# Moving the single value tiles of an attention kernel, and spreading the last statistics by TensorE

**Profile.** How to read it: one execution, slowest core, us unless ns; L and a number is a source line. 1 busy time by engine, 2 the same in 40 slices (tenths; PEclk the granted TensorE clock), 3 DMA queues, 4 the chain that set the end, 5 groups by cost and what they waited for, 6 DMA issues and landing times.

```text
span 4168.4 us, 62442 instructions
## 1 busy us (share of the span) xinstructions
PE 4102.8 (98%) x23200; PEld 2378.8 (57%) x23200; DVE 3305.4 (79%) x3333; ACT 2710.9 (65%) x4868; POOL 3842.7 (92%) x1865
## 2 busy tenths in 40 slices
PE   8999999999999999999999999999999999999996
PEld 5555555555555555555555555555555555555552
DVE  6777887887888788878878887888888788778874
ACT  4666666666666666666666666666666666666664
POOL 4999999999999999999999999999999999999996
PEclk8999999999999999999999999999999999999998
DMA  5323334333344233343332433333432324333321
GB/s 170 82 72 72 78 91 102 84 73 88 81 102 97 72 72 82 87 102 92 82 77 75 102 97 76 69 86 83 117 92 69 79 71 101 97 79 73 79 72 46
DMA packets 173198, 356.57 MB, mean 86 GB/s; under 512 B 32992, under 2 KB 72032, under 8 KB 172896
## 3 DMA queue, kind: packets, MB, share of 16 engines
q1 hardware_dynamic: 172896, 352.58, 34.6%
HBM read 77.21 MB, written 38.27 MB: 28 GB/s over the span
## 4 chain that ended last, share of the span: by engine, by line
PE 95%; ACT 3%; DVE 2%; issue 0%; DMA 0%; SPq 0%; POOLq 0%; ACTq 0%; POOL 0%; DVEq 0%
PE ps_s L674 25%; PE ps_o L702 23%; PE ps_m L689 22%; PE ps_x L767 8%; PE ps_x L748 5%; PE ps_x L778 3%; PE ps_x L726 3%; PE ps_x L732 3%; ACT probs L523 2%; PE ps_x L756 1%; DVE parts L560 1%; ACT parts L468 1%; DVE y L627 1%; PE ps_x L783 0%; DVE row_neg L643 0%
## 5 line engine op out<-in xcount | busy, mean ns | idle before, releaser
L523 ACT ACTIVATE probs<-ps_s 128x512 f32<-128x512 f32 x4096 | 2288.2, 598 | 1293.0 <-PE ps_s L674 1290.1
L446 POOL TENSOR_TENSOR sums<-sums,probs 128x1024 f32<-128x1024 f32 x1280 | 3040.7, 2415 | 46.3 <-ACT probs L523 42.8
L643 DVE TENSOR_REDUCE row_neg<-ps_m 128x1 f32<-128x1024 f32 x2048 | 2437.0, 1212 | 648.6 <-PE ps_m L689 645.3
L674 PE MATMUL ps_s<-q_stack,k_stack 98*128 98x512 f32 x4096 | 1571.0, 441 | 18.5 <-ACT probs L523 10.8
L674 PEld LDWEIGHTS ps_s<-q_stack,k_stack 98*128 98x128 f32 x4096 | 733.1, 188 | 718.9 <-issue 330.2
L689 PE MATMUL ps_m<-k_stack,q_stack 96*128 96x512 f32 x4096 | 1133.2, 398 | 2.8 <-DVE row_neg L643 2.8
L702 PE MATMUL ps_o<-probs,v 128*32 128x512 f32 x8192 | 990.3, 601 | 0.0
L446 POOL TENSOR_TENSOR sums<-probs 128x512 f32<-128x512 f32 x512 | 736.9, 1470 | 239.9 <-ACT probs L523 239.7
L689 PEld LDWEIGHTS ps_m<-k_stack,q_stack 96*128 96x128 f32 x4096 | 768.5, 190 | 188.1 <-DVE row_neg L643 32.1
L702 PEld LDWEIGHTS ps_o<-probs,v 128*32 128x32 f32 x8192 | 214.4, 109 | 450.6 <-issue 409.1
L748 PE MATMUL ps_x<-attn,wo 128*128 128x512 f32 x500 | 253.6, 598 | 0.8 <-DVE attn L595 0.8
(11 more groups left out here) (102 smaller groups left out, 2076.7 us busy)
## 6 DMA issues: line engine op xcount, KB each, us to landing
q_stack<-parts SPq DMA_DIRECT2D x256, 256.0 KB, 4.1
k_stack<-parts SPq DMA_DIRECT2D x256, 256.0 KB, 4.4
scratch<-in_x SPq DMA_DIRECT2D x32, 1024.0 KB, 5.0
q_stack<-parts SPq DMA_DIRECT2D x256, 128.0 KB, 4.4
k_stack<-parts SPq DMA_DIRECT2D x256, 128.0 KB, 4.0
y<-in_x SPq DMA_DIRECT2D x32, 1024.0 KB, 5.1
scratch<-stat_q SPq DMA_DIRECT2D x256, 128.0 KB, 2.7
out_y<-y SPq DMA_DIRECT2D x32, 1024.0 KB, 4.0
```

Source lines behind the costliest of these rows:

```text
L446: pool.tensor_tensor(acc, first, probs[:, u % PRING, cols], ALU.add).then_inc(summed, 1)
L523: act.activation(probs[:, u % PRING, j * HALF:(j + 1) * HALF], ps_s[:, j % 2, :], ACT.Exp, scale=SCALE).then_inc(exp_done, 1)
L643: dve.tensor_reduce(row_neg[:, step % 2, c:c + 1], ps_m[:, c % 2, :], mybir.AxisListType.X, ALU.max, negate=True).then_inc(chunk_maxed, 1)
L674: pe.matmul(ps_s[:, j % 2, :], k_stack[0:ROWS, s // 2, j, t * P:(t + 1) * P], q_stack[0:ROWS, s // 2, s % 2, j, :], start=True, stop=True) ...
```

**Starting point.**

- median of three executions: 4172.23 us
- profiled execution: its own time: 4170.19 us
- profiled execution: span: 4168.4 us
- TensorE (PE) busy: 4102.8 us, 98%
- GpSimd (POOL) busy: 3842.7 us, 92%
- VectorE (DVE) busy: 3305.4 us, 79%
- ScalarE (ACT) busy: 2710.9 us, 65%
- chain that ended last, by engine: PE 95%, ACT 3%, DVE 2%
- exponentials, L523: 4096 times, mean 598 ns
- copies of value tiles, L477, in the middle of the span: 128x512: 599 ns, 128x256: 378 ns

**Computes.**

```python
qkv = jnp.einsum('balc,adc->bald', xa, W_in) + b_in[None, :, None, :]
q, k, v = jnp.split(qkv, 3, axis=-1)               # then reshaped to (b, A, L, NH, dh)
scores = jnp.einsum('balhd,bamhd->bahlm', q * scale, k)
attn = jax.nn.softmax(scores, axis=-1)
o = jnp.einsum('bahlm,bamhd->balhd', attn, v).reshape(b, A, L, c)
o = jnp.einsum('balc,adc->bald', o, W_out) + b_out[None, :, None, :]
y = o + xa
mu = jnp.mean(y, axis=-1, keepdims=True)
var = jnp.mean((y - mu) ** 2, axis=-1, keepdims=True)
y = (y - mu) * jax.lax.rsqrt(var + EPS) * gamma + beta
```

**Patch.** The singles move from slots 6 and 22 to slots 12 and 20, and are now made in one piece, after the fourth score tile of the slot; slots 6 and 22 get doubles. In the last turn the mean and the reciprocal root no longer go through transfers: four matmuls of TensorE (contraction over 32 rows each, with weights of 1/32) put them into four PSUM ranges, and VectorE subtracts or multiplies with them in four pieces of 256 columns for each half of `y`. All other turns keep the transfers.

```diff
-    (5, END, "mean", 0, LAST), (6, END, "v", (0, 1), NEXT), (8, END, "qk", 0, NEXT),
-    (9, END, "rowsum", 0, CUR), (10, END, "qk", 1, NEXT), (12, END, "v", (1, 2), NEXT),
+    (5, END, "mean", 0, LAST), (6, END, "v", (0, 2), NEXT), (8, END, "qk", 0, NEXT),
+    (9, END, "rowsum", 0, CUR), (10, END, "qk", 1, NEXT), (12, END, "v", (2, 1), NEXT),
     (13, MID, "maxrow", 2, CUR), (13, END, "var", 0, LAST), (14, END, "qk", 2, NEXT), (16, END, "qk", 3, NEXT),
-    (17, END, "rowsum", 1, CUR), (18, END, "v", (3, 2), NEXT), (20, END, "v", (5, 2), NEXT),
-    (21, MID, "maxrow", 3, CUR), (22, END, "v", (7, 1), NEXT), (24, END, "qk", 4, NEXT),
+    (17, END, "rowsum", 1, CUR), (18, END, "v", (3, 2), NEXT), (20, END, "v", (5, 1), NEXT),
+    (21, MID, "maxrow", 3, CUR), (22, END, "v", (6, 2), NEXT), (24, END, "qk", 4, NEXT),
...
+        share_banks = (ps_m[:, 1, HALF:HALF + QUARTER], ps_s[:, 0, 0:QUARTER], ps_s[:, 1, 0:QUARTER], ps_o[:, 0:QUARTER])
...
-                if LAST in has:
+                if LAST in has and CUR in has:
                     sp.wait_ge(x_freed, turn.filled("mean", 0) + 1)
                     spread_stat()
...
+            pool.memset(share[:, :], 1.0 / DH).then_inc(const_made, 1)
...
+            def shared(m, op, done):
+
+                for j in range(4):
+                    part = y[:, m, j * QUARTER:(j + 1) * QUARTER]
+                    ins = dve.tensor_tensor(part, part, share_banks[j], op)
+                ins.then_inc(done, 1)
...
                     for m in CENTRE.get((u, place), ()):
+                        if turn.edge(PAIRS):
+                            dve.wait_ge(stat_shared, 1)
+                            shared(m, ALU.subtract, centred)
+                            continue
...
                     for m in RESCALE.get((u, place), ()):
+                        if turn.edge(PAIRS):
+                            dve.wait_ge(stat_shared, 2)
+                            shared(m, ALU.mult, y_scaled)
+                            continue
...
+                if kind == "v" and i[1] == 1:
+                    if part == 0:
+                        return
+                    part = 0
+                    whole = True
+                else:
+                    whole = False
...
-                    first, count = i
-                    kt, place = (first + part, part) if count == 2 else (first, 0)
-                    for t in range(CT) if count == 2 else (part,):
+                    kt, place = i[0] + part, part
+                    for t in range(CT):
...
+            def share_stat():
+                for j in range(4):
+                    rows = slice(DH * j, DH * (j + 1))
+                    ins = pe.matmul(share_banks[j], share[rows, :], stat_q[rows, :], start=True, stop=True,
+                                    tile_position=(DH * j, 0))
+                ins.then_inc(stat_shared, 1)
...
+                    if turn.edge(PAIRS) and u == CENTRE_SLOT:
+                        pe.wait_ge(x_freed, turn.filled("mean", 0) + 1)
+
+                        pe.wait_ge(o_normed, p.at(STEPS, 0))
+                        share_stat()
+                    if turn.edge(PAIRS) and u == SPREAD[0] + 1:
+                        pe.wait_ge(rstd_spread, PAIRS)
+                        pe.wait_ge(centred, CT * PAIRS)
+                        share_stat()
```

More of the change, by code:

```diff
@@ L89 @@
 SPREAD = (17, 2)
+CENTRE_SLOT = 7
 RESCALE, AFFINE = {(24, 2): (0,), (25, 2): (1,)}, {(25, 4): (0,), (27, 4): (1,)}
@@ L198, in build @@
         mean_w = sb("mean_w", [P, DH])
+        share = sb("share", [P, P])
         row_neg = sb("row_neg", [P, 2, CHUNKS])
@@ L253, in build @@
         stat_loaded = sem("stat_loaded")
+        stat_shared = sem("stat_shared")
         var_made = sem("var_made")
@@ L410, in _ @@
             pool.memset(eps[:, :], EPS).then_inc(const_made, 1)
-            pool.wait_ge(const_made, 4)
+            pool.memset(share[:, :], 1.0 / DH).then_inc(const_made, 1)
+            pool.wait_ge(const_made, 5)
             pool.memset(k_stack[QROWS:ROWS, :, :, :].bitcast(F32), 1.0).then_inc(const_made, 1)
@@ L661, in _ @@
             pe.wait_ge(const_loaded, 48)
-            pe.wait_ge(const_made, 5)
+            pe.wait_ge(const_made, 6)
             pe.wait_ge(w_lo_made, 1)
@@ L783, in fill @@
                     ins = pe.transpose(bank[0:CHUNKS, 0:P], row_neg[:, i % 2, :], ident[:, :])
-                if part == 1 or kind not in IN_PARTS:
+                if part == 1 or whole or kind not in IN_PARTS:
                     ins.then_inc(x_filled, 1)
```

**Predicted.** The prediction took TensorE to bound the full turns, except where ScalarE's exponentials set the pace. Its sum was 4172.2 - 9.3 (full turns) - 5.5 (last turn) = 4157.4 us, range 4151 to 4165 us.

**Outcome.** New time over old: 0.9962, so close to no change.

The changed kernel takes 4157.72 us (median of seven, 4154.21 to 4162.1) against 4172.99 us of the kernel before (4169.95 to 4176.22). The ratio is 0.9962, with a 95% interval of 0.9953 to 0.9971: faster by 0.38%. The profiled execution has a span of 4152.4 us and took 4154.21 us, 3.5 us under the median, so it flatters the change a little.

What follows compares the result with a forecast made beforehand.

Steps and rivals of the forecast that it cites:

- 5.5 us: Last turn: forecast gain from spreading by TensorE instead of transfers, 2 x (4.65 - 1.1 - 0.8), about 5.5 us.
- TensorE bounds the full turns, except where exponentials pace it: Full turns: TensorE sets the time, but ScalarE's exponentials do where TensorE has too little work between score tiles.
- one piece in place of two alters nothing: Single value tiles: making one in one piece would still leave two exponentials in a row, so its 0.33 us stays.
- the 0.33 us lost beside a single: Slots 22 and 23: 6.86 us against 6.53 us for their matmuls; the excess was to move along with the single.
- the 0.15 us beside the row maxima: Slots 20 and 21: about 0.15 us over their matmuls' 7.36 us, expected to vanish as the copy shrinks to 378 ns.
- the copy's 0.38 us would add itself to the paced stretch: Where exponentials pace TensorE: cost (0.38 - 0.15) x 62 = 14 us, less 5.5 us, about 4181 us; slower 0.04.
- 0.30 us a turn: Full turns: 2 x 0.15 us saved a turn beside the row maxima, over 31 turns about 9.3 us.
- 1.1 us for a spread by TensorE: Last turn: four small matmuls with their hand-over take about 1.1 us, against 4.65 us from first transfer to user.
- 0.8 us more of VectorE: Last turn: VectorE's two instructions of 1.18 us become eight of 0.4 us each, 0.8 us more a time.

**Why the prediction was right, and where its steps were not.**

The forecast was 4157.4 us; 4157.72 us was measured. The direction and the two sources of the gain were right. That the number fits to 0.3 us is partly luck: two errors in the middle turns cancelled, and the last turn gained 6.4 us where 5.5 us were forecast.

**The main cause.** TensorE waits less for ScalarE around the value tiles, and in the last turn TensorE spreads the two statistics in place of transfers. The first is worth 8 to 9 us over the 31 turns that make value tiles, the second 6.4 to 6.7 us. With the new slots and the single in one piece, and the transfers kept, the kernel took 4165.1 us; with the spreading by TensorE alone it took 4167.3 us; before, it took 4173.0 to 4174.0 us. In a middle turn TensorE's waits for ScalarE around the value tiles shrank by about 0.47 us, 0.24 us of that was lost again to a wait for VectorE, and 0.25 us was left (127.13 us a turn before, 126.88 us after; rounded).

**That TensorE bounds the full turns, except where exponentials pace it: right, but not complete.** TensorE's busy time did not change (4102.8 and 4102.4 us), and the time came out of waits behind ScalarE, whose share of the chain fell from 3% to 1%. VectorE bounds a place too, as told below.

**That one piece in place of two alters nothing: wrong.** The prediction let the 0.33 us lost beside a single move along with it. The runs show that one piece saves 0.12 us per single: slots 20 and 21 take 6.98 us with two pieces and 6.86 us with one, and the kernel 4161.8 against 4157.7 us. With the halves around the fourth score tile, that tile is finished only after ScalarE could have taken it, and the two last exponentials need 1.20 us. When third and fourth scores come together, the two need 1.09 us, as the second starts 0.49 us after the first, although each lasts 0.60 us. The Trainium skill, page "ScalarE: Activation LUTs", section "What ACT_TABLE_LOAD costs", has back-to-back instructions of this engine overlap by about 93 ns; the trace agrees roughly, with 0.11 us (2 x 0.60 - 1.09).

**That the 0.15 us beside the row maxima would vanish: right, but the reason given was not needed.** The prediction named the copy that shrinks from 599 to 378 ns. With a copy of 600 ns put back for the single, slots 20 and 21 stayed at 6.87 us and the kernel at 4157.2 us. The matmul work before the copy shrank too: six matmuls instead of twelve stand behind the third score tile, so that the copy can follow the exponential and the next exponentials are done before TensorE wants their banks. This alone is enough. Whether the shorter copy alone would have been enough is open; by an estimate from the trace of the kernel before, the exponentials would then have ended 0.14 us after the start of the third score tile of the next slot in place of 0.36 us, which is in time. The fear that the copy's 0.38 us would add itself to the paced stretch and cost 14 us did not come true, and even the copy of 0.60 us cost nothing there.

**That 0.30 us a turn would all reach the end: a missing term.** The slots 6, 7, 12, 13 and 20 to 23 gained 0.47 us, more than the forecast 0.30 us, but slots 24 to 27 grew from 16.20 to 16.44 us. From its first multiplication with the reciprocal root in slot 24 on, VectorE works there without an idle stretch (two such multiplications, two transposes, a reciprocal and a normalisation of the attention, beside the maxima), and at slot 27 TensorE waits for a bank that VectorE frees. With the two multiplications cut to a quarter of their columns, the rest left unscaled, the stretch took 16.20 us again and the kernel 4153.5 us. What made VectorE late is the first multiplication, which grew from 1.22 to 1.45 us: it ends 1.08 us after a GpSimd addition, and GpSimd's ten additions in a row take 23.6 us in both kernels, so what TensorE gains in slots 20 to 23 (0.24 us) GpSimd does not gain. In all seven kernels with full multiplications the stretch is 14.95 to 14.99 us plus this one multiplication, which takes 1.22 to 1.46 us. That GpSimd is the source is read from the traces; no run shortened its additions. The prediction never asked what stands next in the turn. Its two omissions, one piece and this wait, were each worth about 0.2 us a turn and cancelled.

**The last turn: right in kind, one term mis-sized.** Forecast were 1.1 us for a spread by TensorE in place of 4.65 us by transfers, and 0.8 us more of VectorE, each twice, for a gain of 5.5 us in all. The transfers had taken 4.67 and 4.61 us, and the spreads by TensorE come to the forecast 1.1 us on average. The hand-over, from the last instruction before the matmuls to VectorE's start, took 0.83 us the first time and 1.35 us the second. The granted TensorE clock was 1.00 (2.4 GHz) in the first and 0.50 (1.2 GHz) in the second, and the leading matmuls ran 0.48 and 0.79 us. Between the two TensorE had stood still for 4.0 us, and the sixteen matmuls of the variance behind that pause already ran at 0.50. The mis-sized term is VectorE's: eight pieces of 256 columns cost 0.38 us more than two of 1024, not 0.8. Alone one takes 0.42 us, but in a row they start 0.33 us apart. From the matmuls of the mean to the end, the last stretch fell from 23.00 to 16.63 us, by 6.4 us. In the kernel before, the last of the four transfers took 2.68 us, behind three issues of 0.60 us each.

**The size.** 7.6 + 6.4 = 14.0 us from the traces against 15.3 us between medians is within the spread of the executions (8 us from lowest to highest after the change).

**What to carry to other kernels.**

Where a two-bank ring couples two engines, look at how work is placed between the tiles and not only at how much there is. Here, tiles that arrived together let ScalarE run its instructions overlapped, and the filler work did better behind them in one block. When a wait behind one engine is removed, follow the turn further to the next place where another engine has no gap, and subtract what it takes back; here it was half. Look there also at engines that are not on the chain: in the middle turns GpSimd never stood on it, and yet the end of its additions fits how late VectorE was. In this last stretch, which nothing else fills, the hand-over by small matmuls was 3.3 to 3.8 us shorter than that by transfers each time.

**What the hardware showed that was not expected.**

In the last full turn, VectorE's two multiplications of `y` take 20.84 us together (the first alone 19.70 us), against 1.18 us each in the last turn, where GpSimd rests. Timeline of the kernel before:

```profile
4077.48 20.98 POOL L446 TENSOR_TENSOR sums<-sums,probs 128x1024 f32<-128x1024 f32 x9
...
4098.42 4.98 POOL L446 TENSOR_TENSOR sums<-probs 128x512 f32<-128x512 f32 x4
...
4084.78 20.84 DVE L627 TENSOR_TENSOR y<-y,scratch 128x1024 f32<-128x1024 f32 x2
```

and of the changed kernel:

```profile
4067.59 23.31 POOL L454 TENSOR_TENSOR sums<-sums,probs 128x1024 f32<-128x1024 f32 x10
...
4077.23 15.88 DVE L650 TENSOR_TENSOR y<-y,scratch 128x1024 f32<-128x1024 f32 x2
```

Here VectorE's multiplication ends 1.08 us after GpSimd's unbroken row of additions does (4098.42 + 4.98 = 4103.40 us before, 4067.59 + 23.31 = 4090.90 us after), and ScalarE behind it waits too (4.8 us before). Across the eight kernels the pair took 20.8 us in four with full columns and 15.9 us in three, with both old and new slots on either side, so the difference does not follow the slots. The Trainium skill, page "SBUF — State Buffer", section "SBUF: two separate sides", calls the port pair that VectorE and GpSimd share an exclusive lock, taken by VectorE instructions with two SBUF inputs; the durations here fit that for a single instruction. It stays open why VectorE lost to so many additions in a row: in the middle turn shown above the second multiplication, of 1.87 us in the kernel before, got in between two additions of a row without a gap. The pieces that read PSUM in the last turn met no GpSimd work, so no run here shows them beside it. The last full turn took 112.1 to 116.4 us in the profiled executions, and it stays open what of that this wait explains.
